# The first projection in another order: rows and casts on ScalarE, tile 0 finished ahead of tile 1

### What does this kernel compute?

```python
def _layernorm(x, axis=-1, eps=1e-05):
    m = jnp.mean(x, axis=axis, keepdims=True)
    v = jnp.var(x, axis=axis, keepdims=True)
    return (x - m) / jnp.sqrt(v + eps)
...
    q = (x @ Wq).reshape(b, t, N_HEADS, HEAD_DIM).transpose(0, 2, 1, 3)
    k = (x @ Wk).reshape(b, t, N_KV, HEAD_DIM).transpose(0, 2, 1, 3)
    v = (x @ Wv).reshape(b, t, N_KV, HEAD_DIM).transpose(0, 2, 1, 3)
    q = _apply_rope(q, cos, sin)
    k = _apply_rope(k, cos, sin)
...
x = x + _L0_attn_ref(_layernorm(x, axis=-1), L0_attn_Wq, L0_attn_Wk, L0_attn_Wv, L0_attn_Wo)
```

### What does the change do?

TensorE finishes all passes of tile 0 before the remaining passes of tile 1, turns tiles 6 and 7 in the middle of the tile ahead, and drops eight idle matmuls. ScalarE makes the rows of tiles 2 to 7 (one activation with a scale and a shift that VectorE prepares per pair of tiles) and the six casts. The lists of ScalarE and VectorE, loops before, are written out in a new order. GpSimd's list stays.

```diff
-            for k in range(KT - 1):
-                pe.wait_ge(w_ready, k + 1)
-                for t in range(2):
+            for t in range(2):
+                for k in range(KT - 1):
+                    pe.wait_ge(w_ready, k + 1)
                     for bank, cols in halves:
                         low_pass(t, bank, cols, k)
-            ln.turn(pe, 2)
-            pe.wait_ge(w_hi_done, KT)
-            for t in range(2):
+                pe.wait_ge(w_hi_done, KT)
                 for bank, cols in halves:
                     high_passes(t, bank, cols, KT - 1)
-            ln.turn(pe, 3)
-            pe.wait_ge(w_ready, KT)
-            for t in range(2):
+                pe.wait_ge(w_ready, KT)
                 for bank, cols in halves:
                     low_pass(t, bank, cols, KT - 1).then_inc(made, 1)
+                ln.turn(pe, t + 2)
             for t in range(2, NT):
                 ln.wait(pe, t + 1)
                 for bank, cols in halves:
-                    if t == 2 and bank is kvbank:
-                        keep_busy(nc, idle, ln.bank[(t + 2) % len(ln.bank)], 8)
+                    if t >= QT + 1 and t + 1 < NT and bank is kvbank:
+                        ln.turn(pe, t + 1)
...
-                if t + 2 < NT:
+                if t + 2 <= QT + 1:
                     ln.turn(pe, t + 2)
...
+            def row(t):
+                act.wait_ge(shifted, t // 2)
+                if t >= ln.ring:
+                    act.wait_ge(ln.turned, t - ln.ring + 1)
+                nc.scalar.activation(ln.row[:, t % ln.ring, :], m.x[:, t, :], ACT.Identity, bias=shift[:, t:t + 1],
+                                     scale=ln.rstd[:, t:t + 1]).then_inc(ln.row_ready, 1)
...
             ln.roots(act, 1)
+            row(2)
+            row(3)
+            values_high(0)
             ln.high(act, 2)
+            values_high(1)
+            ln.high(act, 3)
             ln.roots(act, 2)
+            high(0)
+            row(4)
+            row(5)
+            values_high(2)
+            ln.high(act, 4)
+            high(1)
+            out_weights_high(0)
+            values_high(3)
+            ln.high(act, 5)
+            high(2)
+            out_weights_high(1)
             ln.roots(act, 3)
-            for t in range(NT):
-                if t >= 1:
-                    high(t - 1)
-                act.wait_ge(made, 2 * t + 2)
...
-                if t == 0:
-                    ln.high(act, 3)
-                if 2 <= t < NT - 2:
-                    ln.high(act, t + 2)
-                if 1 <= t <= KT:
-                    out_weights_high(t - 1)
+            values_high(4)
+            row(6)
+            row(7)
+            high(3)
+            out_weights_high(2)
+            ln.high(act, 6)
+            values_high(5)
+            high(4)
+            out_weights_high(3)
+            ln.high(act, 7)
+            values_high(6)
+            high(5)
+            casts()
+            high(6)
+            values_high(7)
...
+            ln.variances(dve, 1)
+            ln.inverses(dve, 1)
+            shift_part(1)
+            fill(6)
+            fill(7)
+            ln.variances(dve, 2)
+            ln.low(dve, 2)
+            dve.wait_ge(tables, 16 * 3)
+            rotate_queries(0)
+            ln.inverses(dve, 2)
+            shift_part(2)
+            rotate_keys(0)
+            ln.low(dve, 3)
+            rotate_queries(1)
+            rotate_keys(1)
+            low(0)
+            ln.low(dve, 4)
+            rotate_queries(2)
+            rotate_keys(2)
+            ln.low(dve, 5)
+            ln.variances(dve, 3)
+            low(1)
+            ln.inverses(dve, 3)
+            shift_part(3)
+            rotate_keys(3)
+            rotate_queries(3)
+            low(2)
+            ln.low(dve, 6)
+            fill_queries(4)
+            rotate_keys(4)
+            rotate_queries(4)
+            low(3)
+            ln.low(dve, 7)
+            fill_queries(5)
+            rotate_keys(5)
+            rotate_queries(5)
+            low(4)
+            fill_queries(6)
+            rotate_keys(6)
+            rotate_queries(6)
+            low(5)
+            fill_queries(7)
+            rotate_keys(7)
+            rotate_queries(7)
+            low(6)
```

More of the change, by code:

```diff
@@ L1017, in project0 @@
         rot_b = m.rot_b
-        idle = sb("idle", [P, P], BF16)
+        idle, shift = sb("idle", [P, P], BF16), sb("shift", [P, NT])
+        shifted = sem("shifted")
         ln_rows = m.head[:, 0:QT, :, :].rearrange("p t h n -> p (t h n)")[:, 0:LayerNorm.RING * D]
@@ L1126, in out_weights_high, with values_high, casts @@
                 nc.scalar.activation(m.wo_hi[:, k, :], raw_wo[:, k, :], ACT.Copy).then_inc(wo_hi_done, 1)
+            def row(t):
[4 more added lines that the diff above has]
+                                     scale=ln.rstd[:, t:t + 1]).then_inc(ln.row_ready, 1)
+            def values_high(t):
+                act.wait_ge(made, 2 * t + 2)
+                v = kvbank[t % 2][:, KW:2 * KW].rearrange("p (g x n) -> p g x n", x=2, n=HD0)
+                nc.scalar.activation(m.vw[:, t, :, 0:3:2, 0:HD0], v, ACT.Copy).then_inc(v_read, 1)
+            def casts():
+                act.wait_ge(m.masks, 16 * 2)
+                half = P // 2
+                for to, of in ((m.ident_r, m.ident), (m.ident_b, m.ident), (m.mask_b, m.mask)):
+                    nc.scalar.activation(to[:, :], of[:, :], ACT.Copy).then_inc(cast, 1)
+                for rows in (slice(0, half), slice(half, P)):
+                    nc.scalar.activation(m.mask_d_b[rows, 0, :], m.mask_t[rows, rows], ACT.Copy).then_inc(cast, 1)
+                nc.scalar.activation(m.mask_d_b[:, 1, :], m.mask_t[:, half:P], ACT.Copy).then_inc(cast, 1)
             ln.roots(act, 0)
@@ L1135, in _ @@
             ln.roots(act, 1)
+            row(2)
+            row(3)
+            values_high(0)
             ln.high(act, 2)
+            values_high(1)
+            ln.high(act, 3)
             ln.roots(act, 2)
-            ln.roots(act, 3)
-            for t in range(NT):
-                if t >= 1:
-                    high(t - 1)
-                act.wait_ge(made, 2 * t + 2)
-                v = kvbank[t % 2][:, KW:2 * KW].rearrange("p (g x n) -> p g x n", x=2, n=HD0)
-                nc.scalar.activation(m.vw[:, t, :, 0:3:2, 0:HD0], v, ACT.Copy).then_inc(v_read, 1)
-                if t == 0:
-                    ln.high(act, 3)
-                if 2 <= t < NT - 2:
-                    ln.high(act, t + 2)
-                if 1 <= t <= KT:
-                    out_weights_high(t - 1)
+            high(0)
[9 more added lines that the diff above has]
+            out_weights_high(1)
+            ln.roots(act, 3)
+            values_high(4)
[13 more added lines that the diff above has]
+            values_high(7)
         @block.vector
@@ L1176, in _, with shift_part, free @@
             ln.low(dve, 1)
[L1177 to L1191, removed]
+            def shift_part(part):
+                nc.vector.scalar_tensor_tensor(ln.mine(shift, part), ln.mine(ln.mv[:, :, 0], part), -1.0, ln.mine(ln.rstd, part),
+                                               ALU.mult, ALU.mult).then_inc(shifted, 1)
+            def free(t):
                 if t >= 2:
@@ L1194, in _, with rotate_queries, rotate_keys @@
                     dve.wait_ge(q_ready, t - 1)
+            def rotate_queries(t):
+                dve.wait_ge(made, 2 * t + 1)
+                free(t)
                 rotate_part(nc, m, t, qbank[t % 3][:, :], rot_a[t % 2][:, 0:QW], rot_b[t % 2][:, 0:QW]).then_inc(q_rotated, 1)
[L1196 to L1199, removed]
+            def rotate_keys(t):
                 dve.wait_ge(v_read, t + 1)
+                free(t)
                 rotate_part(nc, m, t, kvbank[t % 2][:, 0:KW], rot_a[t % 2][:, QW:QW + KW],
```

### What did one profiled run look like?

How to read it: one execution, slowest core, us unless ns; L and a number is a source line. 1 busy time by engine, 2 the same in 40 slices (tenths; PEclk the granted TensorE clock), 3 DMA queues, 4 the chain that set the end, 5 groups by cost and what they waited for, 6 DMA issues and landing times. The chain is left out here.

```text
span 1353.9 us, 20450 instructions
## 1 busy us (share of the span) xinstructions
PE 1312.0 (97%) x6779; PEld 1068.6 (79%) x6779; DVE 1037.9 (77%) x2432; ACT 706.1 (52%) x1550; POOL 695.6 (51%) x643
## 2 busy tenths in 40 slices
PE   8899999988998999999999999999999999899999
PEld 6667777765776888888888888888888888688877
DVE  7889898867588887787788777877877878775553
ACT  3488887774353555454545544544545455343433
POOL 5689997772546442542444334425424433256643
PEclk8999999999999999999999999999999999999999
DMA  4100000101102110110111101101101001112222
GB/s 147 31 11 5 9 5 6 36 17 55 39 1 78 32 47 9 40 32 17 32 32 31 40 9 32 40 16 32 40 16 32 24 15 33 34 43 58 66 69 84
DMA packets 61848, 47.23 MB, mean 35 GB/s; under 512 B 12912, under 2 KB 51184, under 8 KB 61488
## 3 DMA queue, kind: packets, MB, share of 16 engines
q1 hardware_dynamic: 61744, 45.92, 11.7%
HBM read 41.69 MB, written 2.10 MB: 32 GB/s over the span
## 5 line engine op out<-in xcount | busy, mean ns | idle before, releaser
L244 DVE CUSTOM_DVE_ANT_0 a_score<-a_score,mask_w 128x384 f32<-128x384 f32 (+3 forms) x384 | 196.7, 558 | 8.6 <-PE a_score L1416 6.2
L2014 POOL TENSOR_TENSOR a_p_lo<-a_prob,a_p_hi 128x512 fp32r<-128x512 f32 (+1 forms) x160 | 185.3, 1183 | 27.2 <-ACT a_p_hi L1856 26.3
L738 ACT ACTIVATE a_pt_hi<-a_ring 128x512 fp32r<-128x512 f32 x160 | 93.9, 597 | 164.7 <-PE a_ring L422 164.7
L896 POOL TENSOR_TENSOR a_rot_a<-a_rot_a,a_rot_b 128x512 f32<-128x512 f32 x79 | 102.3, 1295 | 146.0 <-DVE a_rot_b L600 146.0
L729 ACT ACTIVATE a_prob<-a_score,a_nmax 128x128 f32<-128x128 f32 (+3 forms) x256 | 132.0, 529 | 57.9 <-DVE a_nmax L244 57.9
L365 PE MATMUL a_xo<-h_hi,w_both 128*128 128x512 f32 x384 | 150.5, 392 | 1.9 <-DVE a_rot_b L600 1.4
L367 PE MATMUL a_xo<-h_hi,w_both 128*128 128x512 f32 x384 | 150.3, 391 | 0.0
L366 PE MATMUL a_xo<-h_lo,w_both 128*128 128x512 f32 x384 | 149.5, 389 | 0.0
L901 POOL TENSOR_TENSOR a_p_lo<-a_rot_a,a_p_hi 128x512 fp32r<-128x512 f32 x79 | 102.3, 1296 | 65.7 <-ACT a_p_hi L755 65.7
L580 DVE TENSOR_TENSOR a_pt_lo<-a_ring,a_pt_hi 128x512 fp32r<-128x512 f32 x160 | 108.6, 687 | 32.4 <-ACT a_pt_hi L738 31.5
L574 DVE TENSOR_SCALAR a_prob<-a_prob,a_rinv 128x128 f32<-128x128 f32 (+3 forms) x256 | 106.7, 459 | 4.8
(11 more groups left out here) (437 smaller groups left out, 3680.0 us busy)
## 6 DMA issues: line engine op xcount, KB each, us to landing
raw<-in_L_attn_wq SPq DMA_DIRECT2D x32, 256.0 KB, 2.8
raw<-in_L_attn_wo SPq DMA_DIRECT2D x32, 256.0 KB, 2.6
raw<-in_L_gate_up_t SPq DMA_DIRECT2D x20, 256.0 KB, 3.2
raw<-in_L_down_t SPq DMA_DIRECT2D x20, 256.0 KB, 2.8
raw<-in_L_attn_wk SPq DMA_DIRECT2D x8, 256.0 KB, 2.9
raw<-in_L_attn_wv SPq DMA_DIRECT2D x8, 256.0 KB, 2.9
out<-x SPq DMA_DIRECT2D x8, 256.0 KB, 2.4
x<-in_L_attn_x SPq DMA_DIRECT2D x3, 512.0 KB, 8.4
```

The lines of the kernel that those rows point to most:

```text
L244: return nc.vector.tensor_tensor_reduce(scores, scores, m.mask_w[:, T - n:T], -1.0, LARGE, ALU.add, ALU.min, to)
L738: nc.scalar.activation(pt_hi[:, n % NPT, :], ring[n % 2][:, :], ACT.Copy).then_inc(pt_hi_done, 1)
L896: nc.gpsimd.tensor_tensor(of_a, of_a, of_b, ALU.add).then_inc(summed, 1)
L2014: nc.gpsimd.tensor_tensor(p_lo[:, mm % NP, 0:n], prob[:, mm % NE, 0:n], p_hi[:, mm % NP, 0:n].bitcast(F32), ALU.subtract).then_inc(p_ready, 1)
```

### How long did it take before?

| what | value |
|---|---|
| median of three runs | 1355.27 us (1355.01 to 1357.29) |
| the profiled execution's own time | 1355.73 us |
| its span | 1353.9 us |
| TensorE busy, share of the span | 1312.0 us, 97% |
| VectorE busy | 1037.9 us, 77% |
| ScalarE busy | 706.1 us, 52% |
| GpSimd busy | 695.6 us, 51% |
| granted TensorE clock, mean | 0.994 |

### Faster or slower?

The edit hardly moved the run time (+0.36%).

The changed kernel takes 1359.47 us in the median of seven runs (1358.79 to 1360.73), against 1355.01 us of the kernel before in seven runs: ratio 1.0036, 95% interval 1.0025 to 1.0046. It is slower by 4.5 us.

What follows compares the result with a forecast made beforehand. The prediction took the first projection before the barrier as the bound, held by a loop of waits through VectorE, GpSimd and ScalarE. Stage end plus 3.7 us, clock about half: 1355.3 + 4.2 = 1359.5 us, range 1355.5 to 1362.5.

Steps and rivals of the forecast that it cites:

- the length of a trip: First projection, tiles 3 to 4 and 4 to 5: each round through GpSimd, ScalarE and VectorE costs 7.2 us, together 14.4.
- From the end of tile 5's rotation to the end of the stage: Last stretch of the first projection, through sums, copies, output weight, rotations and last difference: 10.6 us.
- a way to a faster kernel: First projection: trips about 6 us, tile 3 3 us sooner, stage end near 56, kernel 1352.5 us; chance of faster 0.13.
- the start of the ring: End of tile 3's query rotation on VectorE: hardly moves, at 37.3 us against 37.62 before, as TensorE delivers until about 30.2.
- Tile 0's query rotation: Early in the first projection: tile 0 is rotated some 3 us sooner.
- the clock behind the barrier: TensorE, idle for some microseconds before attention, may add about half a microsecond of lower clock.
- the sum: Whole kernel: 3.7 us from the later stage end plus about half a microsecond of clock, 4.2 us on 1355.3.
- the expected gain: VectorE in the first projection: six row instructions and six casts off its line, about 7.5 us, three short ones added.

### Why was the prediction right, and where its steps were off?

**The main cause.** The new lists close a ring through three engines. VectorE's low part of tile 6 stands between the rotations of tiles 3 and 4; it needs ScalarE's high part of tile 6, which stands behind the copies of tile 3's sums, which need GpSimd, which needs the rotation of tile 3 that VectorE has just ended. The same holds for tile 7 with tile 4, and at the end the value copy of tile 7 stands behind tile 6's copies. From the end of tile 3's query rotation to the end of the stage VectorE needed 25.09 us instead of 21.00; the stage ended 4.44 us later and the kernel took 4.5 us longer. With ScalarE's high parts of tiles 6 and 7 put ahead of those copies, and nothing else altered, the kernel took 1355.07 instead of 1359.47 us; with the value copy of tile 7 put ahead alone, 1357.33; with both, 1352.62. The work that ScalarE took over was not the cause: with rows and casts given back to VectorE in the new order, the kernel took 1363.39 us.

**Right: the path and the length of a trip.** I forecast 7.2 us for a trip around the ring, summed from single durations of the kernel before; the two trips took 7.26 and 7.28 us. I had the low part of tile 6 right behind tile 3's query rotation; tile 2's difference of 0.68 us stands between them, and runs inside the wait. Part of that closeness is luck: from the end of the rotation to the query copy, the share of GpSimd's sum, it took 1.78 us (37.97 to 39.75) where I had 1.5; the copies, the output weight and the high part took 2.39 (to 42.14) where I had 2.68, because ScalarE's instructions overlap a little in the timeline; and VectorE's part took 3.09 where I had 3.0. From the end of tile 5's rotation to the end of the stage I forecast 10.6 us, with GpSimd's output-weight difference in front of the last sum; it took 10.55, along that path. I had also named a way to a faster kernel: that the sums run undisturbed while VectorE waits, a trip shrinks to about 6 us and tile 3 comes 3 us sooner. Neither happened. The two sums took 1.66 and 1.67 us, with VectorE's difference of 0.68 us running beside each; the last sum, with VectorE idle, took 1.25.

**Right in kind, off in size: the start of the ring.** I said that tile 3's query rotation, where the first trip begins, would hardly move, since TensorE cannot deliver earlier: forecast 37.3 us for its end, measured 37.97, before 37.62. That put the end of the stage at 62.3 us, and it came at 63.06. TensorE's turn of tile 5 ended at 30.53 us (29.93 + 0.60), against 30.2 forecast. Behind it one small instruction, the variances' addition on 128x2, took 0.83 us, where the same instruction for another pair took 0.17:

```profile
32.91 1.30 POOL L1310 TENSOR_TENSOR wo_lo<-raw_wo,wo_hi 128x512 fp32r<-128x512 f32 x1
...
33.40 0.83 DVE L102 TENSOR_SCALAR n_ve<-n_mv 128x2 f32<-128x2 f32 x1
```

These are lines of all engines' timeline in the changed kernel: the long one ends at 34.23 us, and GpSimd's instruction, which had started first, at 34.21. The Trainium skill, page SBUF — State Buffer, section SBUF: two separate sides, says that VectorE and GpSimd share one pair of ports as an exclusive lock: a GpSimd instruction, or a VectorE instruction in a two-port mode or with two inputs in SBUF, keeps the pair for its whole length if it starts first. These two lines agree with that; in which mode the VectorE instruction ran no row here shows. Tile 0's query rotation came 5.6 us sooner (19.52 against 25.16 us) and its key rotation 3.5 (22.96 against 26.43), where I had said some 3; nothing of that lead reached tile 3.

**Failed: the clock behind the barrier as a term of the sum.** I added half a microsecond for a lower TensorE clock at the start of attention. The lower clock was there: TensorE had stood idle for 6.80 us (1.14 before), its granted clock from 60 to 70 us was 0.69 in the mean, where the kernel before had 1.00, and the same four matmuls (the turn of the first queries) took 1.06 us instead of 0.60. From the end of the stage to VectorE's first reduction of scores it took 67.21 - 63.06 = 4.15 us, before 61.86 - 58.62 = 3.24: 0.9 us more, so that the changed kernel was 5.35 us behind there. But this loss did not reach the end of the kernel. Some 8 us later TensorE waits in both kernels for a transfer of the keys, here first before and then after the change:

```profile
70.78 0.36 PE L1446 MATMUL a_turned<-a_q_max,a_k_both 128*128 128x256 f32 x1 [1.24 <-DMA a_k_both<-a_k_rows]
```

```profile
75.09 0.35 PE L1507 MATMUL a_turned<-a_q_max,a_k_both 128*128 128x256 f32 x1 [0.20 <-DMA a_k_both<-a_k_rows]
```

The transfer was issued 4.33 us later than before (72.19 against 67.86 us), in a queue whose first transfer behind the barrier was issued 4.44 us later (63.35 against 58.91); TensorE's wait shrank from 1.24 to 0.20 us, and behind it the changed kernel is 4.31 us behind. It is 4.37 us behind at the load of the second attention's tables (415.71 against 411.34) and 4.3 at the end of the span. So the later end of the stage, 4.44 us, accounts for the whole loss in these two traces, and the clock for nothing of it. Where that wait is gone, part of the loss stays: with the high parts and the value copy both put ahead, the same matmul started without a wait at 68.78 us, 2.00 us sooner than before the change, although the stage had ended 2.57 us sooner.

**Luck in the sum.** I forecast 3.7 us from the stage and 0.5 from the clock, together 4.2; the traces show 4.44 and about -0.1, together 4.3, and the medians 4.5. Two errors of opposite sign cancel: tile 3 came 0.7 us later than I put it, and the clock's half microsecond was not on the path that ends last.

**Where the expected gain went.** Within the stage VectorE did lose 7.3 us of work, about what I had forecast (7.5 less three short instructions), and before the change it was what ended last there. The Trainium skill, page Perfetto Trace Analysis, section Optimizing Scalar/DVE Operations, says that moving work to ScalarE may make sense where VectorE is saturated. It was, with 19.96 of 21.00 us busy behind tile 3's query rotation, but after the change it was busy for 13.91 of 25.09 us. The time that was freed became waiting. It counted only once the ring was opened: with the high parts and the value copy both put ahead, the stage ended at 56.05 us, 2.6 us sooner than before the change, and the kernel took 1352.62 us, a ratio of 0.9981 (0.9971 to 0.9992) to the kernel before.

### What carries over to other kernels?

When lists of several engines are reordered, follow one tile through all of them and ask whether an instruction for a later tile stands behind one that waits for the engine that needs it; such a ring has a length of its own, which can be added up from single durations. Here it held although, in the first trip, no engine was busy for more than 3.75 of 7.26 us. Put what feeds the next tiles (here the high parts and the value copy) ahead of what only finishes the last one. Taking work off the busiest engine paid here only once that engine's waits were short again, so read its idle times and their releasers and not only its busy time. And before a loss behind a barrier is added to a sum, look whether something else, here a transfer, is waited for anyway a little later.

### What did the runs show that was not expected?

TensorE's clock in the first 20 us differs between executions, though the instructions there are the same in the changed kernel and in the one with the high parts of tiles 6 and 7 moved. In tables of stretches (bounds, length, busy time of TensorE, its weight loads, VectorE, ScalarE and GpSimd, granted clock, DMA share, GB/s), first the changed kernel, then the other:

```profile
10.00:20.00 10.00, 8.59 (x50) 7.14 (x49) 8.51 (x21) 3.94 (x7) 6.20 (x11) 1.00 0.67 234
```

```profile
10.00:20.00 10.00, 10.00 (x48) 8.61 (x48) 8.07 (x20) 4.20 (x8) 6.18 (x11) 0.78 0.67 240
```

The granted clock is 1.00 of the full 2.4 GHz in the first and 0.78 in the second, a mean of its two levels, 1.2 and 2.4 GHz. The difference behind tile 3's query rotation started at 37.90 us in the first and at 38.56 in the second. The other two kernels whose lists are the same up to there agree: with the value copy alone moved, the clock was 0.79 in that stretch and the difference started at 38.53 us; with both edits it was 1.00 and 37.70. So single traces of the same start can differ by 0.7 to 0.9 us, and a comparison of pieces is better made from there on. The trace of the kernel before had 0.80 in that stretch, so the 37.62 us at which its rotation ended is on the late side of such a comparison.
